# Channel attention, router and scatter in units of two batches

## What was changed

The units get one PSUM bank each. Unit 0 is begun in the last two steps of token attention. The layer norm scales come from a power on GpSimd in place of Newton steps. The value projection is applied to the tokens (`value_T`) and no longer to the weights (`wv_attn_wo`), the squares of a batch's two tiles are added before their matmuls, and the router reads the raw rows with weights whose column mean was subtracted, scaled afterwards. Routing, ranks and scatter run in three groups, of 4, 8 and 4 tiles.

```diff
+        unit_bank = [banks[7], banks[0], banks[1], banks[2]]
+        value_bank = [banks[7], banks[3], banks[3], banks[3]]
+        ROUTES = ((0, UT), (UT, 3 * UT), (3 * UT, TILES))
+        rank_bank = [banks[4], banks[5], banks[6]]
...
@@ gpsimd
+            def rsqrt3(u):
+                pool.wait_ge(s("var3_ready"), u + 1)
+                k = slice(UT * u, UT * u + UT)
+                pool.tensor_tensor(rr[:, 1, k], ve[:, 1, k], nhalf[:, k], ALU.pow).then_inc(s("scale3_ready"), 1)
+            def square_qc(u):
+                pool.wait_ge(s("qc_copied"), u + 1)
+                link(pool.tensor_tensor(sqc[u], qc[u], qc[u], ALU.mult))
+                pair = sqc[u].rearrange("p (k t d) -> p k t d", t=T, d=D)
+                pool.tensor_tensor(pair[:, :, 0, :], pair[:, :, 0, :], pair[:, :, 1, :], ALU.add)\
+                    .then_inc(s("sqc_ready"), 1)
...
+                if b == B - 2:
+                    pool.wait_ge(s("consts_ready"), 9)
+                    rsqrt2(0, 0, UT)
+                    for m in range(4):
+                        both_inputs(m)
+                    rsqrt2(1, UT, 3 * UT)
+                if b == B - 1:
+                    both_inputs(4)
+                    both_inputs(5)
+                    square_qc(0)
...
-            for g in range(2):
-                pool.wait_ge(s("pos_ready"), g + 1)
-                for k in range(GT * g, GT * g + GT):
-                    pool.indirect_dma_start(slots[:, :], bass.IndirectOffsetOnAxis(ap=pos[:, k:k + 1], axis=0),
-                                            rec[:, k, :], None).then_inc(s("sorted"), 16)
+            pool.wait_ge(s("prob_ready"), 1)
+            pool.wait_ge(s("pos_ready"), 1)
+            pool.wait_ge(s("tn_act"), 1)
+            scatter(0, range(0, UT))
+            pool.wait_ge(s("prob_ready"), 2)
+            pool.wait_ge(s("pos_ready"), 2)
+            pool.wait_ge(s("tn_act"), 2)
+            scatter(1, range(UT, 2 * UT - 1))
+            rsqrt3(3)
+            scatter(1, range(2 * UT - 1, 2 * UT))
+            pool.wait_ge(s("tn_act"), 3)
+            scatter(2, range(2 * UT, 3 * UT))
+            pool.wait_ge(s("prob_ready"), 3)
+            pool.wait_ge(s("pos_ready"), 3)
+            pool.wait_ge(s("tn_act"), 4)
+            scatter(3, range(3 * UT, TILES))
...
@@ scalar, in the last attention step and behind it
+                if b == B - 1:
+                    copy_h2T(0)
                 exps(b, 4)
                 exps(b, 5)
                 exps(b, 6)
+                if b == B - 1:
+                    copy_qc(0)
...
@@ vector, behind the attention steps
+            m = B - 1
+            mask_and_max(0)
+            divide(m)
+            over_sum(0)
+            mask_and_max(1)
+            residual1(m)
+            stats1(m)
+            variance(0, mvB, 3 * UT, TILES)
+            over_sum(1)
+            result(0)
+            shift_of(0, mvB, TILES - T, TILES, 3)
+            norm2(3, range(3 * UT, TILES - T))
+            mask_and_max(2)
+            stats3(0)
+            over_sum(2)
+            shift3(0)
+            route(0)
+            result(1)
+            stats3(1)
+            choose(0)
+            result(2)
+            shift3(1)
+            stats3(2)
+            place(0)
+            mask_and_max(3)
+            probability(0)
+            shift3(2)
+            route(1)
+            over_sum(3)
+            choose(1)
+            probability(1)
+            place(1)
+            result(3)
+            stats3(3)
+            route(2)
+            shift3(3)
+            choose(2)
+            probability(2)
+            place(2)
...
@@ tensor
+            def value_T(u):
+                pe.wait_ge(s("h2T_ready"), u + 1)
+                if u == 0:
+                    pe.wait_ge(s("qc_copied"), 1)
+                ge(pe, s("vT_ready"), u)
+                for k in range(UB):
+                    i = pe.matmul(value_bank[u][:, k * N:k * N + N], wvc[:, :], h2T[:, u, k * N:k * N + N],
+                                  start=True, stop=True)
+                i.then_inc(s("vT_psum"), 1)
+            def rowsT(u):
+                pe.wait_ge(s("y_ready"), u + 1)
+                for t in range(UT):
+                    i = pe.transpose(unit_bank[u][:, t * P:t * P + P], rec[:, UT * u + t, D:2 * D], ident[:, :])
+                i.then_inc(s("yT_psum"), 1)
...
+            pe.wait_ge(s("exp_ready"), B * 8 - 1)
+            x2T(1)
+            pv(B - 1, 1, 3)
+            gram_dots(0)
+            project_c(1)
+            gram_sums(0)
+            oT_back(B - 1)
+            x2T(2)
             pe.wait_ge(s("exp_ready"), B * 8)
+            value_T(1)
+            gram_dots(1)
+            onT_(B - 1)
+            project_c(2)
+            gram_sums(1)
+            attn_wo(0)
+            project_o(B - 1)
+            gram_dots(2)
+            apply_c(0)
+            value_T(2)
+            gram_sums(2)
+            rowsT(0)
+            attn_wo(1)
+            x2T(3)
+            router(0)
+            apply_c(1)
+            attn_wo(2)
+            project_c(3)
+            value_T(3)
+            apply_c(2)
+            gram_dots(3)
+            rowsT(1)
+            rowsT(2)
+            ranks_of_earlier(0)
+            ranks(0)
+            gram_sums(3)
+            router(1)
+            router(2)
+            ranks_of_earlier(1)
+            attn_wo(3)
+            ranks(1)
+            apply_c(3)
+            ranks_of_earlier(2)
+            rowsT(3)
+            router(3)
+            ranks(2)
```

More of the change, by code:

```diff
@@ L470, in newton @@
                     link(pool.tensor_tensor(rt[:, w, k], const(1), rt[:, w, k], ALU.subtract))
[L471 to L475, removed]
+                    mul(rr[:, w, k], g, rt[:, w, k])
                     g = rr[:, w, k]
@@ L569, in evac_onT, with normalised, norm2_last @@
                 act.activation(onT[:, :], aux[0][:, 0:N], ACT.Copy).then_inc(s("onT_ready"), 1)
+            def normalised(dst, src_, which, k):
+                return act.activation(dst, src_, ACT.Identity, bias=shift[:, which, k:k + 1], scale=rr[:, which, k:k + 1])
+            def norm2_last():
+                act.wait_ge(s("shift2_ready"), 1)
+                for k in range(TILES - T, TILES):
+                    i = normalised(tn[:, k, :], x1[:, k, :], 0, k)
+                i.then_inc(s("xn2_act"), 1)
@@ new lines, in norm3, with copy_h2T @@
+            def norm3(u):
+                act.wait_ge(s("shift3_ready"), u + 1)
+                for k in range(UT * u, UT * u + UT):
+                    i = normalised(rec[:, k, 0:D], rec[:, k, D:2 * D], 1, k)
+                i.then_inc(s("tn_act"), 1)
+            def copy_h2T(u):
+                act.wait_ge(s("x2T_ready"), u + 1)
+                act.activation(h2T[:, u, :], unit_bank[u][:, :], ACT.Identity, bias=cols[:, 3:4], scale=cols[:, 2:3])\
+                   .then_inc(s("h2T_ready"), 1)
@@ new lines, in copy_qc, with copy_vT, exp_c @@
+            def copy_qc(u):
+                act.wait_ge(s("qc_ready"), u + 1)
+                act.activation(qc[u], unit_bank[u][:, :], ACT.Copy).then_inc(s("qc_copied"), 1)
+            def copy_vT(u):
+                act.wait_ge(s("vT_psum"), u + 1)
+                act.activation(vT[:, u, :], value_bank[u][:, :], ACT.Copy).then_inc(s("vT_ready"), 1)
+            def exp_c(u):
+                act.wait_ge(s("lg_ready"), u + 1)
+                for k in (UB * u, UB * u + 1):
+                    i = act.activation(at[:, k, :], lg[:, k, :], ACT.Exp, bias=nmx[:, k:k + 1],
+                                       accum_out=ssum[:, k:k + 1])
+                i.then_inc(s("at_ready"), 1)
@@ L599, in _ @@
             steps(step)
[L601 to L609, removed]
@@ L647, in _ @@
-            copy_h2T(1)
-            evac_onT(B - 1)
-            copy_qc(0)
             copy_qc(1)
-            norm2(3)
             copy_h2T(2)
             exp_c(0)
+            copy_vT(1)
+            evac_onT(B - 1)
+            copy_qc(2)
+            copy_wp(0)
+            exp_c(1)
+            copy_vT(2)
+            norm2_last()
+            copy_yT(0)
+            exp_c(2)
+            copy_wp(1)
             copy_h2T(3)
-            exp_c(1)
-            copy_wp(0)
-            copy_qc(2)
@@ L658, in _ @@
-            copy_wp(1)
+            norm3(0)
+            copy_wp(2)
+            exp_r(0)
             copy_qc(3)
-            exp_c(2)
+            copy_yT(1)
+            copy_vT(3)
+            copy_yT(2)
+            norm3(1)
             exp_c(3)
-            copy_wp(2)
+            exp_r(1)
+            norm3(2)
             copy_wp(3)
-            norm3(1)
-            copy_t(0)
-            copy_t(1)
+            copy_yT(3)
+            exp_r(2)
             norm3(3)
-            copy_t(2)
@@ L848, in residual1, with norm2 @@
                                   ALU.add).then_inc(s("x1_ready"), 1)
-            def norm2(u):
-                for k in range(UT * u, UT * u + UT):
```

(127 more changed lines are left out.)

367 lines of the change are left out of this document (135 added, 232 removed).

## The program it belongs to

```python
def layer(x):                                   # x: (8, 256, 128) f32
    x = layernorm(x)                            # x0, the outer residual adds the input again
    x = x + token_diffusion(layernorm(x)*w1+b1) * gamma1
    h = layernorm(x) * ln2_w + ln2_b            # channel diffusion, per batch:
    qk, v = h @ Wqk_c, h @ Wv_c                 # (256, 128), 8 heads of 16 channels
    dot = qk.T @ qk                             # per head, (16, 16)
    logits = (2*dot - q2[:, None] - q2[None, :]) / sqrt(256) * tau_c
    x = x + (softmax(logits) @ v.T).T @ Wo_c * gamma2
    return x

y = x_in + layer(x_in)
t = layernorm(y)                                # (2048, 128)
p = softmax(t @ switch_w + switch_b)            # 8 experts
e = argmax(p)                                   # each token goes to one expert
out = y + (gelu(t @ w1[e] + b1[e]) @ w2[e] + b2[e]) * max(p)
```

## Baseline

| | |
|---|---|
| time before, median of 3 | 245.3 us (245.18 to 249.44) |
| profiled execution: time, span in the trace | 248.49 us, 246.7 us |
| busy: TensorE, VectorE, ScalarE, GpSimd | 172.2, 137.5, 131.0, 91.4 us |
| mean granted TensorE clock | 0.877 |

### Profiler output for the unedited kernel

The page is one execution under the profiler, slowest core; times in us unless marked ns, Lnnn a source line. Parts: engine busy times, 40 slices in busy tenths (PEclk is TensorE's granted clock), DMA queues, the critical chain, the costliest instruction groups (busy, mean ns, idle before and its releaser), DMA issues.

```text
span 246.7 us, 4985 instructions
## 1 busy us (share of the span) xinstructions
PE 172.2 (70%) x1583; PEld 124.9 (51%) x1583; DVE 137.5 (56%) x510; ACT 131.0 (53%) x227; POOL 91.4 (37%) x168
## 2 busy tenths in 40 slices
PE   0170278999999698986975986874000699999980
PEld 0040133444444344433775985764000699999980
DVE  3786729366391816294395187854900157676761
ACT  2021439998999859996507221530040157777750
POOL 7127705153451506200240304007873034455443
PEclk9999999999999979997996899555555589999997
DMA  2516181947739292980000000002671433334100
GB/s 64 167 28 137 35 191 25 233 76 183 168 91 199 61 230 53 227 264 1 0 1 3 0 0 3 0 0 86 200 167 64 117 90 95 98 100 115 45 21 0
DMA packets 49466, 22.44 MB, mean 91 GB/s; under 512 B 36236, under 2 KB 47503, under 8 KB 49440
## 3 DMA queue, kind: packets, MB, share of 16 engines
q1 hardware_dynamic: 47360, 18.42, 32.5%
q0 software_dynamic: 1504, 3.17, 4.1%
q10 hardware_dynamic: 576, 0.53, 0.9%
HBM read 9.36 MB, written 4.81 MB: 57 GB/s over the span
## 4 chain that ended last, share of the span: by engine, by line
PE 40%; DVE 20%; POOL 11%; DMA 10%; issue 8%; SPq 5%; ACT 3%; POOLq 0%; DVEq 0%; ACTq 0%
PE psum L1350 9%; PE psum L1359 8%; POOL slots L515 6%; PE psum L1146 6%; DMA arena<-stackB 5%; DMA xin<-in_x 3%; PE psum L1133 3%; PE psum L1121 2%; POOL stackA L427 2%; SPq L343 2%; PE psum L1231 2%; PE psum L1171 1%; ACT arena L548 1%; DVE bn L740 1%; PE psum L1343 1%
## 5 line engine op out<-in xcount | busy, mean ns | idle before, releaser
L548 ACT ACTIVATE arena<-psum 128x1024 f32<-128x1024 f32 x64 | 63.4, 1036 | 8.8 <-PE psum L1133 8.4
L1146 PE MATMUL psum<-arena,vaug 128*32 128x256 f32 x512 | 36.9, 409 | 0.4 <-ACT oT L564 0.4
L525 POOL DMA_INDIRECT out<-arena x23 | 22.6, 984 | 32.7 <-DVE arena L1093 32.7
L1133 PE MATMUL psum<-arena 64*128 64x256 bf16 x256 | 24.4, 282 | 10.6 <-DMA arena<-stackB 8.1
L1082 DVE TENSOR_TENSOR hpre<-psum,b1j 128x512 f32<-128x512 f32 x23 | 15.9, 691 | 22.4 <-PE psum L1350 22.3
L1350 PE MATMUL psum<-tTj,w1j 128*128 128x128 f32 x184 | 26.0, 288 | 0.0
L1359 PE MATMUL psum<-w2s,hj 128*128 x184 | 25.3, 282 | 0.6 <-ACT hj L684 0.6
L1350 PEld LDWEIGHTS psum<-tTj,w1j 128*128 128x128 f32 x184 | 24.1, 204 | 0.0
L1359 PEld LDWEIGHTS psum<-w2s,hj 128*128 128x128 f32 x184 | 23.2, 198 | 0.8 <-issue 0.8
L515 POOL DMA_INDIRECT slots<-rec,pos x16 | 16.7, 1044 | 17.4 <-DVE pos L1013 12.8
L1133 PEld LDWEIGHTS psum<-arena 64*128 64x128 bf16 x256 | 8.2, 95 | 27.8 <-issue 15.0
(11 more groups left out here) (195 smaller groups left out, 339.5 us busy)
## 6 DMA issues: line engine op xcount, KB each, us to landing
arena<-slots SPq DMA_DIRECT2D x23, 129.0 KB, 2.1
w1s<-in_w SPq DMA_DIRECT2D x8, 256.0 KB, 3.9
w2s<-in_w SPq DMA_DIRECT2D x8, 256.0 KB, 4.1
xin<-in_x SPq DMA_DIRECT2D x1, 768.0 KB, 7.6
slots<-padrec SPq DMA_DIRECT2D x5, 129.0 KB, 3.6
slots<-padrec ACTq DMA_DIRECT2D x4, 129.0 KB, 4.0
b2b<-in_b SPq DMA_DIRECT2D x1, 512.0 KB, 5.0
out<-arena POOLq DMA_INDIRECT x23, 2.3
```

The source lines that it names most:

```text
L525: pool.indirect_dma_start(out_rows, bass.IndirectOffsetOnAxis(ap=recj[:, j, IDENT:].bitcast(I32), axis=0), oj[:, j, :], None, bounds_check ...
L548: act.activation(expo[j % 4][:, :, :, :].rearrange("p t e n -> p t (e n)"), lg_view(j % 2), ACT.Exp).then_inc(s("exp_ready"), 1)
L1133: i = pe.matmul(logit_banks[j % 2][e][:, t * N:t * N + N], keysT[p][rows, t, j, :], qrysT[p][rows, :, j, :], start=True, stop=True)
L1146: i = pe.matmul(pv_bank[32 * jj:32 * jj + 32, half * N:half * N + N], vaug[p][:, t, 4 * g + jj, :], expo[(2 * g + jj // 2) % 4][:, jj % 2, ...
```

## Timing with the edit

The kernel now needs 8.2% less time.

The changed kernel takes 227.01 us (median of 4, 225.66 to 227.53) beside 247.15 us for the kernel before (median of 4, 245.18 to 249.44). The ratio is 0.9185, 95% interval 0.9119 to 0.9251: 8% faster. The profiled execution took 226.86 us, with a span of 225.1 us beside 246.7. The times of the kernel before lie mostly at two levels, near 245 us at a mean granted clock near 0.90 and near 248.5 us at 0.877 (the level of its trace), so a median of it depends on how many executions of each level stand in a set.

The account below looks back on a forecast made before the run. One serial chain from attention to the expert loop was taken to bind, scatters its largest term. Landing near 170 instead of 189.78 us, with 1 to 2 us given back, shifts the loop about 18 us: 227 us, range 219 to 236.

Parts of the forecast that it names:

- the last slot positions end at 165.76 us; only then does GpSimd send its 16 row scatters: Serial chain between attention and expert loop: scatters start at 166.67 us, one about every 1.27 us, last landing 189.78 us.
- 12 x 1.27 = 15.2 us: Scatter train before the expert loop: 12 of 16 scatters run under later units' work, gaining 15.2 us at best.
- 6 to 8 us: Chain from attention to the last positions: less work and an earlier unit 0 take 6 to 8 us off.
- near 158 us: End of the last slot positions in the changed kernel, after 6 to 8 us were taken off the chain.
- near 167 us: End of the last four scatters in the changed kernel, after the first 12 end near 162 us.
- near 170 us: Last scatter's landing ahead of the expert loop, in place of 189.78 us.
- near 146 us: Slot positions of unit 0 in the changed kernel, which release its scatters.
- near 152 us: Slot positions of units 1 and 2 in the changed kernel, which release their scatters.
- Much of its work goes.: Chain ahead of the scatters loses Newton steps, normalised rows before the router, third weight product, half the square-sum products; within 6 to 8 us.
- Unit 0 starts under attention.: Chain ahead of the scatters: unit 0 begins during attention, part of the 6 to 8 us taken off.
- The scatters then bind themselves.: Scatter train in the changed kernel: 12 scatters end near 162 us, the last four near 167, landed near 170 us.
- In-order queues make the units wait for each other: Rival: positions no sooner than 160 us, attention steps 5 us or more longer, about 246 us; chance within 2% 0.05.

## Looking back

### Why the prediction was right, and where its steps missed

The forecast was 227 us with a range of 219 to 236; measured were 227.01 us, ratio 0.9185 (0.9119 to 0.9251). The total was met in part by luck: two of its terms were wrong by like amounts in opposite directions.

**The main cause of the measured outcome.** Expert positions are there much earlier, and with them the train of 16 scatters by indirect DMA, one each 1.27 us, that the expert loop waits for. The first scatter starts at 143.47 in place of 166.67 us, and the last positions are done at 157.08 in place of 172.90 us. Most of this is the shorter way to the positions and not the overlap of the scatters. By the traces 15.8 of 21.6 us are the earlier last positions, and 4.9 us are the shorter stretch from them to the last landing, 12.0 in place of 16.9 us. Runs agree: with every scatter held back until the last positions, the kernel before took 253.09 and the changed one 236.84 us, 16.3 us apart where the kernels themselves are 20.1 us apart. Holding them back cost 6 to 7 us before and 9.8 us after (11.7, if the 1.9 us are counted by which the last positions came earlier in that run), so the greater overlap adds about 5 us, within 3 to 6.

**The step that missed: "the last slot positions end at 165.76 us; only then does GpSimd send its 16 row scatters".** That row of the chain of waits belonged to the first of two groups. The second group's positions end at 172.90 us, when five scatters had gone out; the kernel before already overlapped its train in part. From this misreading came two wrong terms. The stretch behind the last positions was put at 24 us before and the overlap at 12 x 1.27 = 15.2 us "at best"; the stretch was 16.9 us, and the overlap is worth about 5 us more than before. The shortening of the way to the last positions was put at 6 to 8 us and is 172.90 - 157.08 = 15.8 us.

That the last positions came "near 158 us" (157.08) is luck: the 158 us are the misread 165.76 us less those 6 to 8 us, a start 7.1 us too early and a shortening about 9 us too small. From there on the forecast of the times held, within 1 to 2 us: the last four scatters "near 167 us" (last start 164.87, its end 165.83) and landed "near 170 us" (169.04). The positions ahead of them did not hold, they were 5 us early: those of unit 0, put "near 146 us", ended at 141.1 us, and those of units 1 and 2, put "near 152 us", at 146.7 us. As the last landing of the kernel before, 189.78 us, was read rightly, the difference came out. A small slip beside it: from first to last start of 16 scatters there are 15 steps and not 16, 20.31 / 15 = 1.35 us on average; 1.27 us is that of a plain step, and a slow scatter (1.79 us in place of 0.97) and two slightly longer ones make up the rest.

**"Much of its work goes."** Right, and the largest piece shown is the router on raw rows. With the router back on normalised rows, and its work moved behind them, the kernel took 235.01 us, 8.0 us more: 2.6 us at the first scatter, but 8.2 us at the last positions. Between the scale of unit 3 (the last of the four units) and its routing 5.6 us then lie (shift 0.17, normalised rows 1.66, transposes 1.13, copy 0.60, router 1.89 us, with handovers), where the raw-row router needs 0.1 us. That taking the Newton steps away gains anything is not shown: with the power on GpSimd put into the kernel before, the time was 248.87 us beside 248.82, a gain of 2.7 us at best. The power takes 1.65 us for 8 columns and 1.05 us for 4, and the shift behind it lasted 2.3 in place of 0.17 us beside GpSimd's next long add. That happened inside attention too, where it made TensorE wait 3.88 in place of 2.13 us and the last residual come 3.1 us later. The change cuts the two such adds into eight of 0.7 us; the power with the adds cut, and nothing else, was not tried. The rest of the 16 us was not taken apart: the order of one unit behind the other, the third weight product, fewer square-sum products and TensorE's clock (0.66 before and 1.00 after from 130 to 140 us) came together, and no run separates them.

**"Unit 0 starts under attention."** Small: with unit 0 begun only behind the loop the kernel took 228.39 us, 1.4 us more. By the traces the first scatter was 1.5 us and the last landing 1.0 us later. The forecast gave no price for it alone.

**"The scatters then bind themselves."** Only half right. Two idle powers in the middle of the train, which made the last four scatters 2.2 us late, cost nothing by the medians, 226.69 us beside 227.01; 2.6 us of needless row statistics ahead of the last positions cost nothing either, 226.78 us. The last landing was 2.71 us long with the later train and 5.54 us with the later positions. From 160 to 165 us in the changed kernel the DMA engines were busy 0.99 of the time, with scatters and padding writes together. That backlog was not in the forecast, nor was the last landing's 4.17 us in place of 2.80; that the one causes the other is read from the rows and not shown by a run.

**"1 to 2 us for what is inserted in the last attention step".** About right. The last exponential of attention starts at 115.33 in place of 114.16 us. The last residual comes 4.4 us later (126.75 and 122.31 us), as channel units now go ahead of it in the queues; the chain of waits that ends the kernel does not pass through it.

**"In-order queues make the units wait for each other"**, the strongest way to no gain, did not come in the changed kernel, but it was real: with the router back on normalised rows GpSimd stood 3.75 us ahead of its last four scatters, waiting for the last positions.

### What to carry to other kernels

Before counting what an overlap will bring, list every instance of the row that releases the train, in the view of its tile: the chain of waits shows only the one on its path, and a kernel that already overlaps in part has less to gain there. When a serial train (here 16 instructions of GpSimd) waits for a result, look first at what stands between the last input and that result, and move scale and shift behind the linear step, so that transposes and matmuls run beside the statistics. Once train and last result end together in the same DMA engines, either can be 2 us late at little cost, as the landing changes with it; delay each alone to see whether that point is reached. An operation moved to another engine also moves into that engine's queue and beside its long instructions, so cut those first.

### What the hardware showed unexpectedly

A small VectorE instruction can last as long as a large one of GpSimd. In the kernel before, a subtraction on 8 columns took 2.31 us, from 124.03 to 126.34 us, while GpSimd's 1,024-column add ran from 123.92 to 126.32 us; in the kernel before with only the power put in, the shift ended within 0.03 us of such an add. The Trainium skill, page "SBUF — State Buffer", section "SBUF: two separate sides", says that VectorE and GpSimd share one pair of ports as an exclusive lock for a whole instruction, taken on VectorE's side by an instruction in a two-port mode, or by one with two SBUF inputs against a GpSimd instruction that reads SBUF. Both cases agree with that rule: one is a `tensor_scalar` between SBUF tiles, though no row shows its mode, the other has two SBUF inputs, and the adds read SBUF.

One of the 16 scatters is slow (2.12 us in place of 0.96). It is the one still in flight when VectorE goes from the 736-column multiply of the bias table to the reduction behind it, and it ends with the reduction, not with the multiply. VectorE's rows of the changed kernel, beside the slow scatter's 161.18 to 163.30 us:

```profile
161.04 1.42 DVE L1151 TENSOR_TENSOR arena<-past,b1s 128x736 f32<-128x736 f32 x1
162.49 0.92 DVE L1154 TENSOR_REDUCE b1j<-arena 128x92 f32<-128x736 f32 x1
```

The reduction ends at 163.41 us. In the kernel before the slow scatter ends at 179.01 and the reduction at 179.11 us, with the router back on normalised rows 171.67 and 171.77, with the needless row statistics 164.50 and 164.61. With all scatters of the changed kernel held back, the scatter that starts at 158.93 us runs beside the multiply alone (159.09 to 160.51 us) and takes 0.96 us; the next, from 160.19 us, takes 1.17 us and ends at 161.36 us, the reduction at 161.46. The cause is not shown. The same page, section "Who interferes with whom", says that a `tensor_reduce` never contends with GpSimd on trn2; these five pairs of ends do not fit that easily, though spans on GpSimd are rough.
